# Moving two thirds of a subtraction from VectorE to GpSimd, with the additions and stores a step or more later

## The diff under test

VectorE writes the biased logits of tiles 1 and 2 to `shift_sb` in SBUF rather than back to PSUM, in the order 1, 2, 0. GpSimd subtracts the largest from these two in place; VectorE does so for tile 0 alone. GpSimd issues the addition of group s-5 after the subtractions of group s. STORE_LAG goes from 7 to 8, and GpSimd's three places for the next image's statistics move by four or five steps.

```diff
-STORE_LAG = 7
+STORE_LAG = 8
+ADD_LAG = 5
...
-POOL_VARIANCES_AT, POOL_SQUARES_AT, POOL_RSTD_AT = 133, 136, 141
+POOL_VARIANCES_AT, POOL_SQUARES_AT, POOL_RSTD_AT = 138, 140, 145
...
+            def shift(g):
+
+                pool.wait_ge(lowered, g + 1)
+                for t in (1, 2):
+                    own = tile(shift_sb, g % RING, t)
+                    done = pool.tensor_scalar(own, own, top[:, g % RING, t:t + 1], None, ALU.subtract)
+                done.then_inc(shifted_too, 1)
+
+            def add(g):
                 wait_group(pool, scaled, g)
                 pool.tensor_tensor(group_columns(g), group_columns(g), y_sb[:, g % RING, :],
                                    ALU.add).then_inc(added, 1)
+
+            for s in range(G + ADD_LAG):
+                if s < G:
+                    b, k = divmod(s, STEPS)
+                    shift(s)
...
+                if s >= ADD_LAG:
+                    add(s - ADD_LAG)
...
             def largest(g):
-                for t in range(TILES):
+                wait_group(dve, logits_turned, g - RING)
+                for t in (1, 2, 0):
                     own = tile(logit_ps, g % BANKS, t)
-                    last = dve.tensor_tensor_reduce(own, own, bias_sb[:, :], 1.0, LOWEST, ALU.add, ALU.max,
+                    to = own if t == 0 else tile(shift_sb, g % RING, t)
+                    done = dve.tensor_tensor_reduce(to, own, bias_sb[:, :], 1.0, LOWEST, ALU.add, ALU.max,
                                                     top[:, g % RING, t:t + 1])
-                last.then_inc(maxed, 1)
+                    if t == 2:
+                        done.then_inc(lowered, 1)
+                done.then_inc(maxed, 1)
 
             def shift(g):
-                wait_group(dve, logits_turned, g - RING)
                 dve.wait_ge(maxed, g + 1)
-                dve.tensor_tensor(shift_sb[:, g % RING, :].rearrange("p (t k) -> p t k", t=TILES),
-                                  logit_ps[:, g % BANKS, 0:TILES * K].rearrange("p (t k) -> p t k", t=TILES),
-                                  top[:, g % RING, :].unsqueeze(2).broadcast_to((P, TILES, K)),
-                                  ALU.subtract).then_inc(shifted, 1)
+                dve.tensor_scalar(tile(shift_sb, g % RING, 0), tile(logit_ps, g % BANKS, 0),
+                                  top[:, g % RING, 0:1], None, ALU.subtract).then_inc(shifted, 1)
...
             def turn_logits(g):
                 wait_group(pe, probs, g - BANKS)
                 pe.wait_ge(shifted, g + 1)
+                pe.wait_ge(shifted_too, g + 1)
```

More of the change, by code:

```diff
@@ L116, in program @@
         shifted = sem("shifted")
+        lowered = sem("lowered")
+        shifted_too = sem("shifted_too")
         logits_turned = sem("logits_turned")
@@ L262, in _ @@
                                    ALU.add).then_inc(added, 1)
+            for s in range(G + ADD_LAG):
+                if s < G:
+                    b, k = divmod(s, STEPS)
+                    shift(s)
+                    if b + 1 < B:
+                        if k == POOL_VARIANCES_AT:
+                            own_variances(b + 1)
+                        if k == POOL_SQUARES_AT:
+                            squares(b + 1)
+                        if k == POOL_RSTD_AT:
+                            inverse_std(b + 1)
+                if s >= ADD_LAG:
+                    add(s - ADD_LAG)
         @block.scalar
```

## The computation

```python
def _L0_conv_ref(X, pattern, Wq, bq, Wk, bk):
    pat_k = pattern @ Wk.T + bk
    qry = jnp.einsum('bnld,ed->bnle', X, Wq) + bq
    weight = jnp.einsum('kd,bnld->bnlk', pat_k, qry) / jnp.sqrt(D)
    weight = jax.nn.softmax(weight, axis=3)
    return jnp.einsum('bnlk,kd->bnld', weight, pattern)
...
x = x + _L0_conv_ref(_gn(x), pattern, Wq, bq, Wk, bk)
```

## Baseline

| | |
|---|---|
| median of three runs | 2557.24 us |
| the profiled execution, its own time | 2564.17 us |
| its span in the profile | 2562.4 us |
| TensorE matmul busy | 2426.8 us (95%) |
| VectorE busy | 2223.9 us (87%) |
| ScalarE busy | 2093.2 us (82%) |
| GpSimd busy | 1227.7 us (48%) |
| chain that ended last | PE 73%, DMA 23% |
| moved by DMA | 641.91 MB, mean 251 GB/s |

### One profiled run, no edit

How to read it: one execution, slowest core, us unless ns; L and a number is a source line. 1 busy time by engine, 2 the same in 40 slices (tenths; PEclk the granted TensorE clock), 3 DMA queues, 4 the chain that set the end, 5 groups by cost and what they waited for, 6 DMA issues and landing times.

```text
span 2562.4 us, 72615 instructions
## 1 busy us (share of the span) xinstructions
PE 2426.8 (95%) x21672; PEld 2411.3 (94%) x21672; DVE 2223.9 (87%) x10958; ACT 2093.2 (82%) x6001; POOL 1227.7 (48%) x1241
## 2 busy tenths in 40 slices
PE   0499999999999999999999999999999999999998
PEld 0499999999999999999999999999999999999998
DVE  7898988988889988999889898898888989877776
ACT  0388888888888888888888888888888888888887
POOL 0154545544544445544455454554445545555555
PEclk9999999999999999999999999999999999999999
DMA  9758786688856887578875788658886677532554
GB/s 391 293 205 284 282 295 219 225 284 283 281 213 235 287 284 279 204 250 289 295 269 195 280 290 290 234 211 276 287 290 226 223 271 270 199 141 112 204 196 176
DMA packets 156622, 641.91 MB, mean 251 GB/s; under 512 B 17616, under 2 KB 18000, under 8 KB 156240
## 3 DMA queue, kind: packets, MB, share of 16 engines
q1 hardware_dynamic: 97920, 401.12, 46.5%
q10 hardware_dynamic: 58320, 236.15, 23.8%
HBM read 401.28 MB, written 235.93 MB: 249 GB/s over the span
## 4 chain that ended last, share of the span: by engine, by line
PE 73%; DMA 23%; DVE 1%; SPq 1%; issue 0%; ACT 0%; POOL 0%; ACTq 0%; POOLq 0%; DVEq 0%
PE logit_ps L495 24%; PE mix_ps L510 24%; PE xT_ps L478 13%; DMA out_dram<-x_sb 12%; PE turn_ps L503 12%; DMA x_sb<-in_x_dram 8%; DMA slab<-in_x_dram 2%; DVE stats L327 1%; SPq L165 1%; DMA out_dram<-slab 1%; PE logit_ps L459 0%; DVE shift_sb L380 0%; ACT y_sb L281 0%; PE logit_ps L466 0%; PE logit_ps L453 0%
## 5 line engine op out<-in xcount | busy, mean ns | idle before, releaser
L261 POOL TENSOR_TENSOR x_sb<-x_sb,y_sb 128x384 f32<-128x384 f32 x840 | 842.5, 1003 | 845.5 <-ACT y_sb L281 844.9
L373 DVE CUSTOM_DVE_ANT_0 logit_ps<-logit_ps,bias_sb 128x128 f32<-128x128 f32 x3600 | 953.8, 321 | 254.2 <-PE logit_ps L495 238.7
L281 ACT ACTIVATE y_sb<-mix_ps,rsum 128x128 f32<-128x128 f32 x3600 | 1064.5, 367 | 50.6 <-DVE rsum L389 22.7
L495 PE MATMUL logit_ps<-M_sb,xT_sb 128*128 128x128 f32 x7200 | 1003.4, 276 | 6.1 <-DVE shift_sb L380 6.1
L510 PE MATMUL mix_ps<-pat_aug,prob_sb 128*128 128x129 f32 x7200 | 1003.1, 276 | 1.8 <-ACT prob_sb L288 1.7
L274 ACT ACTIVATE xT_sb<-xT_ps 128x384 f32<-128x384 f32 x1200 | 590.8, 492 | 408.3 <-PE xT_ps L478 391.0
L495 PEld LDWEIGHTS logit_ps<-M_sb,xT_sb 128*128 128x128 f32 x7200 | 899.9, 192 | 8.1 <-DVE shift_sb L380 7.7
L510 PEld LDWEIGHTS mix_ps<-pat_aug,prob_sb 128*128 128x128 f32 x7200 | 899.6, 192 | 4.0 <-ACT y_sb L281 3.0
L380 DVE TENSOR_TENSOR shift_sb<-logit_ps,top 128x384 f32<-128x384 f32 x1200 | 656.3, 547 | 28.3 <-DVE top L373 0.9
L327 DVE BATCH_NORM_STATS2 stats<-slab 128x6 f32<-128x360 f32 x1280 | 662.7, 529 | 17.6 <-DMA slab<-in_x_dram 17.6
L288 ACT ACTIVATE prob_sb<-turn_ps 128x384 f32<-128x384 f32 x1200 | 600.9, 501 | 2.4 <-PE turn_ps L503 2.0
(11 more groups left out here) (43 smaller groups left out, 72.5 us busy)
## 6 DMA issues: line engine op xcount, KB each, us to landing
slab<-in_x_dram SPq DMA_DIRECT2D x400, 576.0 KB, 6.5
x_sb<-in_x_dram SPq DMA_DIRECT2D x280, 576.0 KB, 4.7
out_dram<-x_sb ACTq DMA_DIRECT2D x280, 576.0 KB, 4.5
out_dram<-slab ACTq DMA_DIRECT2D x120, 576.0 KB, 3.1
Wk_sb<-in_L_conv_Wk_dram ACTq DMA_DIRECT2D x1, 64.0 KB, 4.2
pat_aug<-in_L_conv_pattern_dram ACTq DMA_DIRECT2D x1, 64.0 KB, 5.7
Wq_sb<-in_L_conv_Wq_dram ACTq DMA_DIRECT2D x1, 64.0 KB, 7.0
bq_sb<-in_L_conv_bq_dram ACTq DMA_DIRECT2D x1, 0.5 KB, 8.4
```

What stands on the lines that cost most here:

```text
L261: pool.tensor_tensor(group_columns(g), group_columns(g), y_sb[:, g % RING, :], ALU.add).then_inc(added, 1)
L281: last = act.activation(tile(y_sb, g % RING, t), tile(mix_ps, g % BANKS, t, C, W1), ACT.Copy, scale=rsum[:, g % RING, t:t + 1])
L373: last = dve.tensor_tensor_reduce(own, own, bias_sb[:, :], 1.0, LOWEST, ALU.add, ALU.max, top[:, g % RING, t:t + 1])
L495: last = pe.matmul(tile(logit_ps, g % BANKS, t), tile(xT_sb, g % RING, t), M_sb[:, b % 2, :], start=True, stop=True)
```

## On the chip

New time over old: 1.0884, so slower.

The changed kernel takes 2789.9 us (2786.07 to 2793.57, four runs), the kernel before 2562.12 us in its four runs beside it: a ratio of 1.0884, interval 1.0844 to 1.0925. That is slower by 228 us. The profiled execution took 2788.78 us, its span is 2786.7 us.

The account below looks back on a forecast made before the run. TensorE was taken to bound the kernel, 2426.8 of the 2562.4 us span. The later store would add about 70 us, a third of a 210 us ceiling, with at most 6.1 us won back: 2625 us, range 2575 to 2685 us.

Parts of the forecast that it names:

- GpSimd has time for two tiles: GpSimd, per group: two subtractions at 0.67 us beside its 1003 ns, together 1.67 us in a 2.02 us step.
- The store a step later overfills the loop: x_sb buffer loop: 14.3 us for 12.1 us of work, up to 1.0 us per chunk; about 70 us taken.
- ceiling of 210 us: x_sb loop: up to 1.0 us per chunk, about 30 chunks in each of seven batches with loads ahead.
- The landings did get shorter, as was argued: Stores' landings: slower pace leaves DMA engines less crowded, so about a third of the ceiling; strongest opposing case 2551 us.
- The last batch should not wait: Last batch: it loads nothing ahead, so the x_sb loop should cost it no wait.
- VectorE's saving lies off the path, at most 6.1 us: VectorE's subtraction over one tile, not three: 0.35 us less per group, winning back at most 6.1 us of shift_sb waits.
- Two steps are enough for the hand-over to TensorE: GpSimd to TensorE: TensorE turns a group's logits two steps after making them, so the hand-over fits.

## Afterwards

### Why the prediction was wrong

It forecast slower, 2625 us with 2575 to 2685 us; the kernel takes 2789.9 us. The direction was right, the range missed by 105 us.

- **The main cause has two parts.** GpSimd became the slowest engine: it starts a group every 2.13 us where TensorE needs 2.02. The changed kernel with stores that write a ninth of the output, so that no buffer comes free late, takes 2692.9 us, 135 us over before. And the loop of the buffers of x_sb (store, landing, reload, first transpose two chunks later) no longer closes in time, because the store goes out later: the old kernel with nothing changed but the store one step later takes 2691.7 us, 133 us over before. Both together cost 228 us, 40 less than their sum; taking either out of the changed kernel gives 97 or 98 us back.
- **"GpSimd has time for two tiles": this step failed.** The prediction took each subtraction as a third of the 1003 ns addition, 0.67 us for two, and 1.67 us per group in a step of 2.02 us; it put all of GpSimd's work off the path. The two subtractions take 1.16 us by the spacing of starts, the addition 0.97 us: 2.13 us per group, more than TensorE's 2.02. Columns alone don't give the price: with one broadcast tensor_tensor over the 256 columns in place of two tensor_scalar over 128, GpSimd takes 614 ns, less than the 0.67 us of the prediction, and the kernel 2692 us in place of 2790. So 0.67 us was about right for one wide instruction, and wrong for the two instructions of another form that the diff shows. The kernel before had only a weak warning in its own trace, the rows below this list: GpSimd's addition took 865 ns over 320 columns and 1003 ns over 384, so a sixth fewer columns saved 138 ns and not 167, and a power of a single column took 550 ns.
- **"The store a step later overfills the loop": right, and the term was mis-sized.** The prediction read that store, landing, reload and transpose take 12.3 us where two chunks of work take 12.1 us, and that a store one step later must stall TensorE. With this alone changed, TensorE's wait for x_sb goes from 27.2 us to 107.9 us. The prediction took 70 us, a third of its ceiling of 210 us; this step alone cost 133 us. The wait for x_sb grew by 80.7 us, not far from the 70. What was left out is what comes with such waits: of the 124.9 us by which the profiled span grew, 31.3 are longer matmul time at a granted clock of 0.987 in place of 0.998, and 12.3 are waits for shift_sb. The landings did get shorter, as was argued: the median store out of x_sb went from 4.5 to 3.8 us and the reload from 4.7 to 4.1 us, 1.3 us against the 2.0 us by which the store is later.
- **"The last batch should not wait": right for the loop, wrong for the time.** From the start of the last image's inverse deviation to the end, where nothing is loaded for a next image, the kernel with only the store later takes 320.7 us against 318.6 before. The changed kernel needs 338.1 us there, all of the difference at GpSimd's pace.
- **"VectorE's saving lies off the path, at most 6.1 us": borne out.** Its subtraction fell from 547 to 338 ns, its busy time from 2223.9 to 1930.9 us, and it now waits 698.5 us for TensorE's logits. With the wide instruction and the store's step put back, TensorE's wait for VectorE's subtraction was 6.7 us, against 6.1 before, and the kernel was still 48 us slower than before.
- **"Two steps are enough for the hand-over to TensorE": right.** TensorE waited 3.8 us in all for GpSimd's subtractions.
- **A dependence that the prediction didn't see:** the additions come behind the subtractions, and the store waits for them; the prediction took the store's step as the only thing that makes it late. With that step put back alone the changed kernel took 2805.3 us, 15 us more: a store is then issued 0.03 us after the addition's end, in ScalarE's order it stands ahead of the scaling and the exponential, and TensorE's wait for the exponentials went from 11.1 to 157.2 us. With GpSimd relieved by the wide instruction, putting the step back does pay, 2605.2 us in place of 2691.6; but the store still goes out 0.8 us later against TensorE's transposes than before, as it waits for the addition, TensorE waits 49.1 us for x_sb, and 48 us of the cost stay.

```profile
L242 POOL TENSOR_TENSOR spread<-spread,dev 128x320 f32<-128x320 f32 x8 | 6.9, 865 | 0.6
...
L246 POOL TENSOR_TENSOR rstd<-var_eps,minus_half 128x1 f32<-128x1 f32 x8 | 4.4, 550 | 2.5 <-DVE var_eps L360 2.5
```

What stays open: whether the form of GpSimd's instruction or its width makes two small ones cost so much, as the wide one changed both. The 40 us by which the two costs together are less than their sum were not measured by themselves. At GpSimd's pace of 2.13 us two chunks of work take 12.8 us in place of 12.0 to 12.1, so the loop has more room; that fits, but is argued only.

### What to carry to other kernels

Half idle is not half free: price work on an engine by the spacing of starts of instructions of the same form and shape, instruction by instruction, and compare the new sum per step with the pace of the engine that leads; if it is close, try one wide instruction in place of several, which gave 98 us here. When a job moves behind another in an engine's order, follow its result to the store and the buffer that it frees: a loop with no room to spare turns lateness into stalls: here a store issued one step, 2.0 us, later raised TensorE's waits for a reload from 37 to 63 and cost 133 us.

### What the hardware showed that was not expected

- GpSimd took 614 ns for one subtraction of 128x256 as tensor_tensor with a broadcast operand, and 631 ns for one of 128x128 as tensor_scalar, 0.57 and 0.58 us by the spacing of starts; from its additions 730 ns had been estimated for the wide one. The Trainium skill, page "GPSIMD Engine Reference", section "4.1 Engine selection", calls one-input operations on GpSimd roughly line-rate. At 128 columns the trace differs, and the measurement decides: 0.58 us per instruction against VectorE's 338 ns for the same form out of PSUM.
- GpSimd's pace did not depend on how busy VectorE was. In the old kernel with two added GpSimd subtractions on idle data the additions start 2.13 us apart with VectorE busy 209.0 of 240 us; in the last image of the changed kernel they start 2.13 us apart with VectorE busy 152.7 of 260 us. So the subtractions did not take 0.58 us because VectorE stood in their way.
- Waits of a few microseconds cost matmul time on top. Windows of the changed kernel around a stall (length, busy us of PE, PEld, DVE, ACT and POOL, then the granted clock, the DMA share and GB/s):

```profile
920.00:925.00 5.00, 2.94 (x27) 2.75 (x25) 3.42 (x19) 2.83 (x9) 5.00 (x9) 1.00 0.92 311
925.00:930.00 5.00, 4.89 (x30) 4.90 (x31) 1.65 (x10) 2.41 (x7) 2.89 (x4) 0.66 0.69 281
930.00:935.00 5.00, 5.00 (x48) 5.00 (x47) 4.02 (x25) 4.36 (x14) 4.52 (x8) 1.00 0.64 215
```

TensorE had stood for 2.16 us waiting for x_sb; then the granted clock of the next stretch is 0.66, which is a mixture of 2.4 and 1.2 GHz, and six logit matmuls take 1.28 us in the chain where they take 0.67 us three microseconds later. The Trainium skill, page "TensorE: Matmul & The Clock Gate", section "What's actually happening", has the clock at one of just these two levels, depending on how busy TensorE was; the trace agrees, 1.28 being nearly twice 0.67. Over the whole span the clock was 0.984 to 0.987 in the three kernels in which TensorE waited 108 to 118 us for x_sb, in some 60 waits of up to 3.1 to 3.9 us. It was 0.997 with 37.6 us in 57 waits of at most 2.0 us (two added subtractions on idle data) and 0.999 without any (stores of a ninth of the output), although GpSimd set the pace in both.
